# Vision block with routed experts: bias of the router on VectorE, stacked embedding rows, reordered reciprocals

**Trace summary.** One profiled execution on the slowest core, in us unless ns is written; L12 is line 12 of the kernel. 1 busy time (PEld: TensorE's weight loads), 2 busy tenths in 40 slices (PEclk: granted clock), 3 DMA queues, 4 the chain that ended last, 5 costly groups with the idle time before them and its releaser, 6 DMA issues.

```text
span 188.2 us, 4236 instructions
## 1 busy us (share of the span) xinstructions
PE 181.1 (96%) x1569; PEld 163.7 (87%) x1569; DVE 115.3 (61%) x278; ACT 111.0 (59%) x382; POOL 83.5 (44%) x79
## 2 busy tenths in 40 slices
PE   7899999999999999998899999999999999999991
PEld 2588887899988888987799999999899999999991
DVE  0745664600266777788847778887457556655653
ACT  3155885166487766668859342675947665865700
POOL 1038859498023333335541034223315758394600
PEclk9999999999999999999999999999999999999997
DMA  5999917756500000029210048899019899321324
GB/s 180 361 408 414 354 26 212 165 138 260 186 5 0 0 3 0 5 51 386 81 73 26 0 158 290 288 388 349 2 22 347 253 340 373 75 28 17 72 78 129
DMA packets 18203, 30.79 MB, mean 164 GB/s; under 512 B 1630, under 2 KB 13621, under 8 KB 18091
## 3 DMA queue, kind: packets, MB, share of 16 engines
q1 hardware_dynamic: 16848, 28.77, 45.3%
q0 software_dynamic: 672, 0.59, 2.4%
q10 hardware_dynamic: 664, 1.18, 1.8%
HBM read 26.31 MB, written 1.80 MB: 149 GB/s over the span
## 4 chain that ended last, share of the span: by engine, by line
PE 79%; ACT 8%; DVE 5%; DMA 4%; issue 1%; DVEq 0%; SPq 0%; ACTq 0%
PE bank L1327 15%; PE bank L1343 12%; PE bank L1061 12%; PE bank L1163 8%; ACT e_sb L536 7%; PE bank L1035 7%; PE bank L1206 4%; DMA patches_sb<-patches 4%; PE bank L1143 3%; PE bank L1126 2%; DVE neg_max L742 2%; PE bank L1018 2%; PE bank L984 2%; PE bank L1114 1%; PE bank L1354 1%; PE bank L990 1%
## 5 line engine op out<-in xcount | busy, mean ns | idle before, releaser
L536 ACT ACTIVATE e_sb<-bank,neg_max 111x111 f32<-111x111 f32 (+1 forms) x96 | 31.7, 354 | 13.3 <-DVE neg_max L742 13.3
L392 POOL TENSOR_TENSOR e_sb<-e_sb,row_inv 111x444 f32<-111x444 f32 (+1 forms) x24 | 20.1, 845 | 35.9 <-DVE row_inv L761 35.9
L1327 PE MATMUL bank<-xe_sb,w 128*128 128x93 f32 x256 | 29.8, 275 | 0.2 <-issue 0.2
L1327 PEld LDWEIGHTS bank<-xe_sb,w 128*128 128x128 f32 x256 | 29.2, 192 | 0.5 <-issue 0.4
L424 POOL TENSOR_TENSOR w_lo<-w,w_hi 128x1024 fp32r<-128x1024 f32 x8 | 21.3, 2666 | 9.3 <-ACT w_hi L599 5.9
L599 ACT ACTIVATE w_hi<-w 128x1024 fp32r<-128x1024 f32 x16 | 16.0, 1050 | 9.7 <-PE bank L1343 9.7
L1061 PE MATMUL bank<-lnT_hi,w_hi 128*128 128x296 f32 x64 | 20.7, 324 | 0.2 <-DVE kT_sb L775 0.2
L536 ACT ACTIVATION_READ_ACCUMULATOR e_sb<-bank,neg_max 111x1 f32 (+1 forms) x96 | 20.8, 217 | 0.0
L640 ACT ACTIVATE bank<-bank,b_sb 128x93 f32<-128x93 f32 x64 | 15.8, 313 | 6.0 <-PE bank L1327 6.0
L1061 PE MATMUL bank<-lnT_hi,wqk_lo 128*128 128x296 f32 x64 | 19.2, 299 | 0.0
L1061 PE MATMUL bank<-lnT_lo,w_hi 128*128 128x296 f32 x64 | 19.0, 298 | 0.0
(11 more groups left out here) (161 smaller groups left out, 455.1 us busy)
## 6 DMA issues: line engine op xcount, KB each, us to landing
w<-w SPq DMA_DIRECT2D x16, 1024.0 KB, 7.4
patches_sb<-patches SPq DMA_DIRECT2D x4, 384.0 KB, 8.0
w_raw<-wv SPq DMA_DIRECT2D x1, 1024.0 KB, 10.8
w_raw<-wq SPq DMA_DIRECT2D x1, 1024.0 KB, 13.5
w_raw<-wk SPq DMA_DIRECT2D x1, 1024.0 KB, 16.2
wo_sb<-wo SPq DMA_DIRECT2D x1, 1024.0 KB, 18.5
wT_sb<-wT ACTq DMA_DIRECT2D x2, 384.0 KB, 5.2
b_sb<-b SPq DMA_DIRECT2D x1, 744.0 KB
```

The costliest lines, as they stand in the source:

```text
L392: pool.tensor_tensor(e, e, row_inv[0:n, g % 2, b, :].unsqueeze(2).to_broadcast([n, 4, n]), ALU.mult).then_inc(norm_ready, 1)
L536: act.activation(e_sb[0:n, g % 2, b, j, 0:n], score_bank(g, b)[0:n, j * W3:j * W3 + n], ACT.Exp, bias=neg_max[0:n, g % 2, b, j:j + 1], acc ...
L1327: last = mm(bank[UP_BANKS[q]][:, k * CAP:(k + 1) * CAP], w1_sb[e][:, c, hc * 128:(hc + 1) * 128], xe_sb[:, c, e, :], start=c == 0, stop=c ...
```

**Starting point.**

- median of three runs: 189.76 us (189.5 to 189.79)
- the profiled execution: own time, span: 190.04 us, 188.2 us
- PE busy: 181.1 us (96%)
- VectorE (DVE) busy: 115.3 us (61%)
- ScalarE (ACT) busy: 111.0 us (59%)
- GpSimd (POOL) busy: 83.5 us (44%)
- mean granted TensorE clock: 0.994
- chain that ended last: PE 79%, ACT 8%, DVE 5%, DMA 4%

**Reference program.**

```python
proj = einsum('bnk,dk->bnd', patches, W) + b
h = concatenate([cls, proj], axis=1) + pos_embedding
# attention: 16 heads of 64, scores outside the band set to 0 (37 tokens: all are inside)
attn = softmax(Q @ K.T)
h = h + (attn @ V) @ Wo + bo
# experts: two of eight for each token, each with room for 93 tokens
logits = layernorm(h) @ router_w + router_b
gates = softmax(logits)
topk_idx = top_k(gates, 2)
pos = cumsum(expert_mask, axis=0) - 1
out = gelu(buf @ w1 + b1) @ w2 + b2
h = h + einsum('ned,ne->nd', gathered, gates * valid)
```

**Change tried.** Three parts. The embedding rows and the selection matrix are loaded twice, to partitions 0 to 38 and 64 to 102, with zeros between; the high part stands in the first copy and the low part in the second, so that one product does for two. In the attention steps for which the next maximum is taken early, and that lie ahead of the output projection (steps 7, 8 and 9 of 0 to 11), the first reciprocal stands ahead of the copies of the transposes. The bias of the router is loaded to all partitions and added by VectorE, from PSUM into the SBUF logits, in place of a product on TensorE and a copy on ScalarE; the choice then reads SBUF.

```diff
+LOW_ROWS = 64
+ALL_ROWS = LOW_ROWS + EMB_ROWS
...
-            act.dma_start(emb_sb[:, :], emb).then_inc(emb_in, 16)
-            act.dma_start(sel_sb[:, :], emb_sel).then_inc(emb_in, 16)
+            act.wait_ge(rows_zero, 2)
+            for first_row in (0, LOW_ROWS):
+                act.dma_start(emb_sb[first_row:first_row + EMB_ROWS, :], emb).then_inc(emb_in, 16)
+                act.dma_start(sel_sb[first_row:first_row + EMB_ROWS, :], emb_sel).then_inc(emb_in, 16)
...
-            act.wait_ge(emb_in, 32)
+            act.wait_ge(emb_in, 64)
...
-            def copy_logits(t):
-                n = TILES[t][1]
-                act.wait_ge(top_at_ready, t + 1)
-                act.activation(logits[0:n, t, :], bank[ROUTER_BANKS[t]][0:n, LOGIT_COLS], ACT.Copy).then_inc(logits_ready, 1)
...
+            dve.memset(emb_sb[32:LOW_ROWS, :], 0.0).then_inc(rows_zero, 1)
+            dve.memset(sel_sb[32:LOW_ROWS, :], 0.0).then_inc(rows_zero, 1)
...
-            dve.wait_ge(emb_in, 32)
-            dve.tensor_copy(emb_hi[:, :], emb_sb[:, :]).then_inc(emb_hi_ready, 1)
+            dve.wait_ge(emb_in, 64)
+            dve.tensor_copy(emb_parts[:, :], emb_sb[:, :]).then_inc(emb_hi_ready, 1)
             dve.wait_ge(emb_hi_ready, 1)
-            dve.tensor_tensor(emb_lo[:, :], emb_sb[:, :], emb_hi[:, :].bitcast(f32), ALU.subtract).then_inc(emb_ready, 1)
-
+            dve.tensor_tensor(emb_parts[LOW_ROWS:ALL_ROWS, :], emb_sb[LOW_ROWS:ALL_ROWS, :],
+                              emb_parts[LOW_ROWS:ALL_ROWS, :].bitcast(f32), ALU.subtract).then_inc(emb_ready, 1)
...
                     late_qk(late_unit(step, 1))
+                    if early_max(step):
+                        inverse_sums(step, 0)
                     if step >= 1:
                         copy_eT(step - 1)
-                    inverse_sums(step, 0)
+                    if not early_max(step):
+                        inverse_sums(step, 0)
...
-                now = bank[ROUTER_BANKS[t]][0:n, LOGIT_COLS]
+                now = logits[0:n, t, :]
                 dve.wait_ge(router_mm, t + 1)
+                dve.tensor_tensor(now, bank[ROUTER_BANKS[t]][0:n, LOGIT_COLS], rb_sb[0:n, :], ALU.add).then_inc(logits_ready, 1)
+                dve.wait_ge(logits_ready, t + 1)
...
-                mm(dst, sel_r[:, s:s + n], emb_hi[:, :], start=False, stop=False)
-                mm(dst, sel_r[:, s:s + n], emb_lo[:, :], start=False, stop=True).then_inc(patch_mm, 1)
+                mm(dst, sel_r[:, s:s + n], emb_parts[:, :], start=False, stop=True).then_inc(patch_mm, 1)
...
-                    mm(dst, lnT_sb[:, c, s:s + n], rw_sb[:, c, :], start=c == 0, stop=False)
-                mm(dst, ones[0:1, 0:n], rb_sb[:, :], start=False, stop=True).then_inc(router_mm, 1)
+                    last = mm(dst, lnT_sb[:, c, s:s + n], rw_sb[:, c, :], start=c == 0, stop=c == DC - 1)
+                last.then_inc(router_mm, 1)
```

More of the change, by code:

```diff
@@ L135, in build @@
         maskR = sb("maskR", [128, 4, W3], bf16)
[L136 to L140, removed]
+        emb_sb = sb("emb_sb", [ALL_ROWS, D], f32)
+        sel_sb = sb("sel_sb", [ALL_ROWS, TOKENS], f32)
+        sel_r = sb("sel_r", [ALL_ROWS, TOKENS], f32r, r_e + 4 * 2 * 1024)
+        emb_parts = sb("emb_parts", [ALL_ROWS, D], f32r, r_e + 4 * (2 * 1024 + TOKENS))
         bqk_sb = sb("bqk_sb", [128, 2, PAIRS], f32)
         rw_sb = sb("rw_sb", [128, DC, EXPERTS], f32)
-        rb_sb = sb("rb_sb", [1, EXPERTS], f32)
+        rb_sb = sb("rb_sb", [128, EXPERTS], f32)
         b1_sb = sb("b1_sb", [128, EXPERTS, HC], f32)
@@ L193, in build @@
         patch0_in = [sem(f"patch0_in{i}") for i in range(2)]
-        emb_hi_ready, emb_ready, sel_ready, sqrt_table, exp_table = sems("emb_hi_ready emb_ready sel_ready sqrt_table exp_table")
+        rows_zero, emb_hi_ready, emb_ready, sel_ready, sqrt_table, exp_table = sems("rows_zero emb_hi_ready emb_ready sel_ready sqrt_table exp_table")
         patches_in = [None] + [sem(f"patches_in{t}") for t in range(1, NT)]
@@ L309, in _ @@
             sp.dma_start(rw_sb[:, :, :], rw.rearrange("(c p) n -> p c n", p=128)).then_inc(router_in, 16)
-            sp.dma_start(rb_sb[:, :], rb.unsqueeze(0)).then_inc(router_in, 16)
+            sp.dma_start(rb_sb[:, :], rb.unsqueeze(0).to_broadcast([128, EXPERTS])).then_inc(router_in, 16)
             sp.dma_start(b1_sb[:, :, :], b1).then_inc(b1_in, 16)
@@ L571, in _ @@
             copy_lnT(NT + 1)
-            act.wait_ge(zero_ready, 5)
-            copy_logits(0)
             copy_oT(NG - 1)
@@ L578, in _ @@
             high_x(1)
-            copy_logits(1)
             copy_lnT(NT + 2)
@@ L582, in _ @@
             std_of(NT + 3)
-            copy_logits(2)
             high_x(3)
@@ L608, in _ @@
             copy_lnT(NT + 4)
-            copy_logits(3)
             high_x(4)
-            copy_logits(4)
             act.wait_ge(shifted_ready, 1)
@@ L856, in _ @@
             dve.wait_ge(zero_ready, 5)
+            dve.wait_ge(router_in, 32)
             choose(0)
```

**Estimate beforehand.** The prediction took TensorE to bound the kernel almost throughout (79% of the chain's span). Embedding -0.2, attention +0.45 and routing -0.55 summed to -0.3 us, from 189.76 to about 189.4 us, within 188.7 to 190.2.

**Outcome.** Run time went up by 0.62%.

The changed kernel takes 191.01 us (190.94 to 191.14 in four runs) against 189.77 us before: 1.24 us slower, ratio 1.0062 with a 95% interval of 1.005 to 1.0075. The forecast was 189.4 us within 188.7 to 190.2.

What follows compares the result with a forecast made beforehand.

Steps and rivals of the forecast that it cites:

- Embedding, forecast 0.2 us won: Embedding stage: five second products go, 0.6 us together in the chain, but only 0.2 us counted as won.
- a late second load as a risk: Embedding: rows are loaded twice, and a late second copy would eat the 0.2 us won.
- the slow case: Whole kernel: late embedding loads move first layer norm by half a microsecond, attention loses its full 0.6 us; 190.3 us.
- The saving on TensorE: Embedding: five second products left out, 0.12 us each in the chain, 0.6 us together.
- Attention, forecast 0.45 us lost: Three attention steps: reciprocal ahead of transposed copies loses 0.3 us in each of two, wins 0.15 us in the first.
- Steps 8 and 9: Attention: transposed copies wait behind the reciprocal for the fourth exponential, 0.3 us lost in each of these two steps.
- The first step: First of the three changed attention steps: exponentials end before the transposes, so 0.15 us won.
- Routing, forecast 0.55 us won: Routing stage: five bias products leave TensorE, small VectorE additions replace them, 0.55 us counted as won.
- The step that VectorE would take over as the limit: Routing: VectorE is nearly full, waiting only 0.32 us before the last slot, so it becomes the limit; 0.55 us won.
- 0.8 us for five additions against products of 1.5 us: Routing: five bias products of 0.31 us leave TensorE; five VectorE operations of about 0.16 us come in.

**Why the prediction was wrong.**

The kernel became 1.24 us slower. The main cause is that the embedding rows and the selection matrix, now loaded twice, were complete 1.9 us later and held up the first layer norm: with that part alone the kernel took 190.84 us, 1.09 us more than before. The reordered reciprocals alone cost 0.49 us more. The router part alone gained 0.38 us. The three sum to +1.20 us.

**Embedding, forecast 0.2 us won: this step failed.** The forecast saw that the stage is ended by a sequence of VectorE and ScalarE that dropping five products hardly shortens, and named a late second load as a risk, for which it put half a microsecond into the slow case and nothing into the sum. The late load cost more than that slow case had for it, and it should have been the likeliest case. Both engines wait for all embedding loads ahead of work that the first layer norm needs. In the trace before, those loads were there at 8.78 us; after them ScalarE idled 0.32 us for the third patch tile, and VectorE 0.71 us for TensorE ahead of the first layer-norm statistics, so there was about 1 us to spare. With two more loads behind a wait for zeros, the last load was issued at 3.57 instead of 2.36 us, and was there at 10.67 us instead of 8.78 us. That is 1.9 us later, more than was to spare, and the first statistics moved from 12.34 to 13.09 us; in this trace of the kernel before, the patches had landed late themselves, so the move is smaller than the 1.09 us between the medians. In the traces 0.5 us of the 1.9 us lie ahead of the first of these loads (issued at 2.17 instead of 1.67 us, behind the wait), 0.7 us in the two more issues, and 0.7 us in a longer way from issue to landing (7.1 instead of 6.4 us); no run took them apart.

The run with the same stacked products but a single load, the second copy made on chip, took 189.54 us, within the error of no difference. That shows the late load as the cause, not the taller product. And the gain was not 0.2 us but none that could be shown, though that run also carried a further ScalarE copy of 0.69 us: from the first statistics to the value projection it took 9.23 to 9.26 us with five products or ten. The saving on TensorE was mis-sized too, 1.6 us by that run's trace instead of 0.6 us, but it went into waiting: with the single load TensorE waited 1.5 us at the end of the stage for the last layer norm, with the embedding part as changed 1.8 us.

**Attention, forecast 0.45 us lost: this held.** Alone, this part cost 0.49 us. VectorE stood at the moved reciprocal for 0.98 us in attention step 8, waiting for exponentials, with a copy behind it whose transpose was finished: in the kernel before it made that copy in this time. The Trainium skill, "PSUM — Partial Sum Buffer", section "Engine vs sequencer instructions", states that VectorE's queue is strictly first in, first out; the trace agrees: the two copies of the transposes start 0.09 us after the reciprocal. Steps 8 and 9 lost about 0.3 us each, as forecast (the operation behind the copies moved 0.29 and 0.31 us further back in the changed kernel). The first step won less than the 0.15 us forecast, about 0.08 us.

**Routing, forecast 0.55 us won: the direction held, the size is open between 0.17 and 0.57 us.** The trace of the router part alone shows 0.17 us less in this stage, and the median of its runs 0.38 us (0.17 to 0.57). The step that VectorE would take over as the limit was right: with neither product nor addition the stage was 1.23 us shorter, so the additions and what came with them took back 1.06 us by the traces. The forecast counted 0.8 us for five additions against products of 1.5 us, and gave no reason for taking 0.55 instead of the 0.7 us that this leaves. It missed a second cost, a collision of VectorE and GpSimd. Without the bias products TensorE reached the transposes of tile 2 0.82 us earlier in the stage, so GpSimd's operation on that tile (the low part of the expert input) started 0.82 us earlier as well; with the additions on VectorE it started 0.11 us ahead of VectorE's first slot comparison (128 x 744, the first of five that make the dispatch matrices), and the comparison took 1.41 instead of 0.93 us. Without the additions, and with ScalarE's copies kept, GpSimd started equally early, but the comparison was 0.17 us ahead of it and took 0.93 us. With the router part and one wait that put the GpSimd operation behind the comparison, the comparison was back at 0.93 us and the stage 0.66 us shorter than before instead of 0.17 us. So half a microsecond of the routing gain was lost to that order. The Trainium skill, "SBUF — State Buffer", section "SBUF: two separate sides", states that VectorE and GpSimd share a port pair as an exclusive lock, among others for a VectorE operation with two SBUF inputs against a GpSimd operation that reads SBUF: whichever starts first has it for its whole instruction. The trace agrees: the comparison exceeds its usual length by 0.48 us when GpSimd is first, and GpSimd's addition of 8 columns takes 0.89 instead of 0.20 us when it comes second.

**What to carry to other kernels.**

Before loading more under a semaphore that several engines wait for, read in the trace how long those engines had to spare at that wait: here about 1 us, and a delay of 1.9 us used that up and pushed back the first layer norm and the end. Before moving an operation forward in an in-order list, compare the end of what it waits for with the times at which the operations behind it were ready. A product removed from a busy TensorE is worth only the distance to the next engine, and it can let an engine further on start early enough to collide: here GpSimd started 0.82 us earlier and held up VectorE by 0.48 us.

**What was not expected of the hardware.**

A load of 90 KB issued at 3.57 us, while the DMA engines moved 352 GB/s, took 7.1 us to land. The collision with GpSimd shows in a VectorE operation of 8 columns as well: the comparison with the first expert's number took 0.73 instead of 0.23 us in tile 1 of the changed kernel, until GpSimd's low part of the first tiles was done. The kernel before has collisions of this kind too: in tile 1 the operation behind it took 0.65 instead of 0.23 us, and the fourth slot comparison 1.29 instead of 0.93 us. What the change added was the one at the first slot comparison.
